# Layer-0 input stage on eight cores: tiles 0 and 1 normalised and multiplied before the other tiles' statistics

**Trace summary.** The page is one execution under the profiler, slowest core; times in us unless marked ns, Lnnn a source line. Parts: engine busy times, 40 slices in busy tenths (PEclk is TensorE's granted clock), DMA queues, the critical chain, the costliest instruction groups (busy, mean ns, idle before and its releaser), DMA issues.

```text
span 195.0 us, 4499 instructions; the slowest of 8 cores (192.4 to 195.0 us)
## 1 busy us (share of the span) xinstructions
PE 172.9 (89%) x1678; PEld 104.5 (54%) x1678; DVE 158.7 (81%) x352; ACT 102.2 (52%) x236; POOL 106.2 (54%) x105
## 2 busy tenths in 40 slices
PE   7179697899999999999999899979799987999974
PEld 2046573344545444345655455755445766888663
DVE  6475979986978777569788878799999999886894
ACT  2024789878898876277574723422405321435451
POOL 5152812059999999970555338822656774613110
PEclk9966999999999999999999999999999999999999
DMA  3839999999100000000000000220000230000001
GB/s 108 213 88 246 285 326 264 353 298 307 34 3 0 5 0 3 0 0 3 0 3 0 2 3 0 45 52 16 17 0 0 45 55 0 3 0 3 0 0 54
DMA packets 13684, 13.83 MB, mean 71 GB/s; under 512 B 5632, under 2 KB 12000, under 8 KB 13408
## 3 DMA queue, kind: packets, MB, share of 16 engines
q1 hardware_dynamic: 12960, 13.03, 23.4%
q10 hardware_dynamic: 704, 0.52, 1.3%
HBM read 12.24 MB, written 0.26 MB: 64 GB/s over the span
## 4 chain that ended last, share of the span: by engine, by line
DVE 31%; POOL 28%; PE 16%; issue 8%; ACT 1%; POOLq 0%; DVEq 0%; ACTq 0%
POOL work L1815 6%; POOL t L1813 6%; POOL t L1817 5%; PE psum L788 4%; DVE mneg L1422 2%; DVE mneg L1493 2%; DVE area L1572 2%; POOL rstd L350 2%; DVE area L1570 2%; DVE less L1609 2%; PE psum L755 2%; PE psum L939 2%; POOL area L1822 2%; PE psum L723 2%; DVE area L1592 2%
## 5 line engine op out<-in xcount | busy, mean ns | idle before, releaser
L1219 ACT ACTIVATE area<-psum 128x320 f32<-128x320 f32 (+1 forms) x96 | 42.2, 496 | 14.1 <-PE psum L710 12.8
L1493 DVE TENSOR_REDUCE mneg<-psum 128x1 f16<-128x1024 f32 x31 | 37.1, 1221 | 9.5 <-PE psum L670 9.4
L710 PE MATMUL psum<-area 128*128 128x320 f16 (+1 forms) x96 | 27.9, 330 | 0.7 <-ACT area L1219 0.4
L723 PE MATMUL psum<-area 128*32 128x160 f32 (+1 forms) x512 | 22.3, 292 | 0.3 <-DVE thr L1435 0.3
L670 PE MATMUL psum<-area 128*128 128x512 f16 x62 | 18.5, 381 | 0.2 <-DVE mneg L1422 0.2
L1830 POOL TENSOR_TENSOR area<-area 128x512 f32<-128x512 f32 (+1 forms) x11 | 14.1, 1283 | 7.1 <-DVE area L1550 7.0
L723 PEld LDWEIGHTS psum<-area 128*32 128x32 f32 x512 | 12.7, 109 | 9.6 <-issue 5.9
L710 PEld LDWEIGHTS psum<-area 128*128 128x128 f16 x96 | 8.9, 97 | 15.8 <-ACT area L1219 8.4
L1813 POOL TENSOR_SCALAR t<-area,thr 128x1408 f16<-128x1408 f32 (+2 forms) x4 | 12.1, 3032 | 9.6 <-DVE thr L1435 9.5
L348 POOL TENSOR_SCALAR rstd<-mv 128x1 f32<-128x1 f32 (+2 forms) x12 | 2.8, 234 | 24.6 <-DVE mv L341 24.6
L904 PE MATMUL psum<-wo_s,area 128*128 128x256 f32 x64 | 15.1, 381 | 0.2 <-ACT area L1264 0.2
(11 more groups left out here) (142 smaller groups left out, 411.8 us busy)
## 6 DMA issues: line engine op xcount, KB each, us to landing
area<-f1w SPq DMA_DIRECT2D x2, 1024.0 KB, 15.0
wq_s<-wq SPq DMA_DIRECT2D x1, 2048.0 KB, 12.3
wo_s<-wo SPq DMA_DIRECT2D x1, 2048.0 KB, 16.8
area<-w SPq DMA_DIRECT2D x2, 704.0 KB, 7.9
area<-x_in SPq DMA_DIRECT2D x4, 256.0 KB, 7.6
area<-vals SPq DMA_DIRECT2D x32, 32.0 KB, 1.9
area<-w SPq DMA_DIRECT2D x1, 640.0 KB, 10.7
wk_s<-wk SPq DMA_DIRECT2D x1, 512.0 KB, 8.5
```

The lines of the kernel that those rows point to most:

```text
L710: MM(bank(score_bank(step, part))[:, 0:heads * group_size(step)], KT[:, j, kt * P:(kt + 1) * P], q, start=True, stop=True).then_inc(st_rea ...
L723: last = MM(psum[QD * h:QD * h + QD, 7, 0:n], V0[:, kt, GJ[r][1], :], prob0[:, step % PR, h * n:(h + 1) * n], start=(kt == 0), stop=(kt == ...
L1219: act.activation(prob0[:, step % PR, part * n:(part + 1) * n], bank(score_bank(step, part))[:, 0:n], ACT.Exp, scale=float(D0) ** -0.5).the ...
L1493: dve.tensor_reduce(mneg[:, which:which + 1], psum[:, b:b + 2, :], AX.XY, ALU.max, negate=True).then_inc(max_done, 1)
```

**Starting point.**

| | before |
|---|---|
| time, median of 3 runs | 196.35 us (195.87 to 196.37) |
| the profiled execution | 196.84 us, span of its slowest core 195.0 us |
| spans of the cores | 192.4 to 195.0 us |
| mean granted TensorE clock of the cores | 0.982 to 0.991 |
| busy, slowest core: PE / DVE / ACT / POOL | 172.9 / 158.7 / 102.2 / 106.2 us |

**Task.**

```python
x = L0_attn_hidden_states                      # (2, 1024, 256)
x = x + _L0_attn_ref(_layernorm(x), Wq, Wk, Wv, Wo)
x = x + _L0_ffn_ref(_layernorm(x), w1, w2, w3)  # weights quantised to -1, 0, 1 by the mean of |w|
x = x + _L1_attn_ref(_layernorm(x), wq, wk, wv, wo)
x = x + _L1_ffn_ref(_layernorm(x), w1, b1, w2, b2)

def _L0_attn_ref(h, Wq, Wk, Wv, Wo):           # 16 heads, 4 key heads, head size 16
    q, k, v = h @ Wq, h @ Wk, h @ Wv
    q, k = _apply_rope(q), _apply_rope(k)
    attn = softmax(q @ k.T / 4)
    return (attn @ v) @ Wo
```

**Patch.** Four things are altered. In all engines' programs the order of the input stage is another: the statistics of tiles 0 and 1 are followed at once by their norm, transposition and product, before the statistics of tiles 2 to 7, and the later tiles are interleaved differently. `ln_pow` takes tiles 0 to 4 one at a time and 5 to 7 together, so `mhalf` is wider. The wait for the qkv weights has a semaphore of its own, apart from that of the two rotary tables; `qkv0` and the first weight loads of the SyncE queue wait for the weights alone, `rope0` for the tables. PE multiplies zeros while it waits for the input: 6 + 2 + 1 products around the first two transpositions. Besides, the memset of `wo0_s` stands behind the last norm of the input tiles on DVE instead of at its start.

```diff
@@ -149,7 +149,7 @@
         stats = sb("stats", [P, NLN, 6])
         mv = sb("mv", [P, NLN, 2])
         rstd = sb("rstd", [P, NLN])
-        mhalf = sb("mhalf", [P, 2])
+        mhalf = sb("mhalf", [P, 4])
         xhi = sb("xhi", [P, KC, SO], F16)
         xlo = sb("xlo", [P, KC, SO], F16)
         KT1 = sb("KT1", [P, GP1, SO])
@@ -220,7 +220,8 @@
 
         xk_loaded = [sem(f"xk_loaded{i}") for i in range(4)]
         ident_loaded = sem("ident_loaded")
-        loaded = sem("loaded")
+        wqkv0_loaded = sem("wqkv0_loaded")
+        tables0_loaded = sem("tables0_loaded")
         rawt_loaded = sem("rawt_loaded")
         rawu_loaded = sem("rawu_loaded")
         x_loaded = sem("x_loaded")
@@ -542,7 +543,7 @@
                                      x_in[2 * i * P:2 * (i + 1) * P, :].rearrange("(t p) d -> p t d", p=P)))
             for i in range(4):
                 e.wait_ge(xk_loaded[i], 16)
-            e.wait_ge(loaded, 16 * 3)
+            e.wait_ge(wqkv0_loaded, 16)
             loads(rawt_loaded,
                   (raw1.rearrange("p (k f) -> p k f", k=KC), w1.rearrange("(k p) f -> p k f", p=P)),
                   (raw2.rearrange("p (k f) -> p k f", k=KC), w2.rearrange("(k p) f -> p k f", p=P)),
@@ -943,29 +944,36 @@
 
 
 
-            for n in range(3):
-                turn_keys(n)
+            keep_warm(6, 7)
+            turn_keys(0)
+            keep_warm(2, 7)
+            turn_keys(1)
+            keep_warm(1, 7)
             qkv0(0)
             qkv0(1)
+            turn_keys(2)
             turn_keys(3)
+            qkv0(2)
             turn_keys(4)
-            qkv0(2)
             qkv0(3)
-            turn_keys(5)
-            for n in range(2):
-                turn_qk(n)
-                qkv0(n + 4)
-            turn_keys(6)
-            turn_keys(7)
-            for n in range(2, 4):
-                turn_qk(n)
-                qkv0(n + 4)
-            for n in range(2):
-                turn_qk(n + 4)
-                first_half(n)
-            for n in range(2, 4):
-                first_half(n)
-                turn_qk(n + 4)
+            qkv0(4)
+            turn_qk(0)
+            turn_qk(1)
+            for n in range(5, 8):
+                turn_keys(n)
+            turn_qk(2)
+            qkv0(5)
+            turn_qk(3)
+            qkv0(6)
+            turn_qk(4)
+            first_half(0)
+            qkv0(7)
+            turn_qk(5)
+            first_half(1)
+            first_half(2)
+            turn_qk(6)
+            first_half(3)
+            turn_qk(7)
             first_half(4)
             keep_warm(2, 4)
 
@@ -1139,9 +1147,9 @@
         @block.scalar
         def _(e):
             e.dma_start(id32[:], ident).then_inc(ident_loaded, 16)
-            for dst, src in ((wqkv0_s[:], wqkv0.rearrange("(k p) f -> p k f", p=P)),
-                             (c0[:].rearrange("p t c -> p (t c)"), cos0), (s0[:].rearrange("p t c -> p (t c)"), sin0)):
-                e.dma_start(dst, src).then_inc(loaded, 16)
+            e.dma_start(wqkv0_s[:], wqkv0.rearrange("(k p) f -> p k f", p=P)).then_inc(wqkv0_loaded, 16)
+            for dst, src in ((c0[:].rearrange("p t c -> p (t c)"), cos0), (s0[:].rearrange("p t c -> p (t c)"), sin0)):
+                e.dma_start(dst, src).then_inc(tables0_loaded, 16)
 
 
             sums = ((P, raw1), (P, raw2), (P, raw3[:, 0:5 * DM]), (64, raw3[0:64, 5 * DM:]), (P, raw4), (P, raw5))
@@ -1271,34 +1279,34 @@
                 act.activation(hid[:, n % NFR, 0:P], bank(up1_bank(t, f))[:, 0:P], ACT.Gelu, bias=b1c[:, f:f + 1]).then_inc(gate_done, 1)
 
 
-            for n in range(3):
-                move_keys(n)
+            move_keys(0)
+            move_keys(1)
             move_qkv(0)
             move_qkv(1)
+            move_keys(2)
+            qk_high(0)
             move_keys(3)
-            qk_high(0)
+            move_qkv(2)
+            qk_high(1)
             move_keys(4)
-            for n in range(1, 3):
-                move_qkv(n + 1)
-                qk_high(n)
+            move_qkv(3)
+            qk_high(2)
             move_qb(0)
             move_qkv(4)
             qk_high(3)
-            move_keys(5)
+            qk_high(4)
             move_qb(1)
-            move_keys(6)
-            move_keys(7)
+            for n in range(5, 8):
+                move_keys(n)
+            move_qkv(5)
             move_qb(2)
-            move_qkv(5)
-            qk_high(4)
             move_qkv(6)
+            qk_high(5)
             weight_sum(0)
-            qk_high(5)
+            move_qkv(7)
             qk_high(6)
-            move_qkv(7)
-            weight_sum(1)
             qk_high(7)
-            for n in range(2, 6):
+            for n in range(1, 6):
                 weight_sum(n)
 
             row(0)
@@ -1424,7 +1432,6 @@
 
             dve.memset(ones[:], 1.0).then_inc(ones_done, 1)
             dve.memset(QTf[TW:P, :].bitcast(U32), 0).then_inc(q_zeroed, 1)
-            dve.memset(wo0_s[:], 0.0).then_inc(wo0_zeroed, 1)
 
             def thresholds():
 
@@ -1441,7 +1448,7 @@
 
             def rope0(u):
                 if u == 0:
-                    e.wait_ge(loaded, 16 * 3)
+                    e.wait_ge(tables0_loaded, 16 * 2)
                 e.wait_ge(v0_out, u + 1)
                 if u >= QR:
                     e.wait_ge(hi_done, u - QR + 1)
@@ -1617,37 +1624,45 @@
                 residual(4, t, bank(4 + t)[:, 0:DM], xd_res)
 
 
-            for n in range(4):
+            for n in range(2):
                 key_stats(n)
-            for n in range(3):
+            for n in range(2):
                 ln_norm(e, 0, n)
-            for n in range(4, 8):
+            for n in range(2, 5):
                 key_stats(n)
+            rope0(0)
+            ln_norm(e, 0, 2)
             ln_norm(e, 0, 3)
+            rope0(1)
             ln_norm(e, 0, 4)
-            rope0(0)
-            rope0(1)
-            ln_norm(e, 0, 5)
-            for n in range(2, 4):
-                ln_norm(e, 0, n + 4)
-                rope0(n)
+            key_stats(5)
+            rope0(2)
+            key_stats(6)
             move_qa(0)
             move_k(0)
+            key_stats(7)
+            rope0(3)
             rope0(4)
-            for n in range(1, 3):
-                move_qa(n)
-                move_k(n)
-            for n in range(3, 5):
-                rope0(n + 2)
-                move_k(n)
+            move_qa(1)
+            move_k(1)
+            for n in range(5, 8):
+                ln_norm(e, 0, n)
+            dve.memset(wo0_s[:], 0.0).then_inc(wo0_zeroed, 1)
+            rope0(5)
+            move_qa(2)
+            move_k(2)
+            rope0(6)
+            move_k(3)
             first_half_max(0)
             rope0(7)
-            for n in range(1, 3):
-                move_k(n + 4)
-                first_half_max(n)
+            move_k(4)
+            first_half_max(1)
+            move_k(5)
+            first_half_max(2)
             first_half_max(3)
+            move_k(6)
+            first_half_max(4)
             move_k(7)
-            first_half_max(4)
 
             for n in range(7):
                 empty(n)
@@ -1781,12 +1796,10 @@
 
             pool.memset(KT[TW:P, :, :].bitcast(U32), 0x3C003C00).then_inc(k_filled, 1)
             e.wait_ge(k_filled, 1)
-            ln_pow(e, 0, 0, 2)
-            ln_pow(e, 0, 2, 2)
-            ln_pow(e, 0, 4, 2)
             e.wait_ge(ident_loaded, 16)
             pool.tensor_copy(id16[:], id32[:]).then_inc(id16_done, 1)
-            ln_pow(e, 0, 6, 2)
+            for n in range(5):
+                ln_pow(e, 0, n)
 
             def qk_low(u):
 
@@ -1835,7 +1848,10 @@
                 pool.tensor_tensor(x[:, t, :], x[:, t, :], b2r[:], ALU.add).then_inc(b2_done, 1)
 
 
-            for n in range(8):
+            qk_low(0)
+            qk_low(1)
+            ln_pow(e, 0, 5, 3)
+            for n in range(2, 8):
                 qk_low(n)
 
             ternary(0)
```

**Outcome.** Change in run time: +4.8%.

| | before | after |
|---|---|---|
| time, median of 4 runs | 196.11 us (195.69 to 196.37) | 205.93 us (205.88 to 206.01) |
| ratio | | 1.048, 95% interval 1.0461 to 1.050 |
| profiled execution: time / longest span | 196.84 / 195.0 us | 206.01 / 204.2 us |
| mean granted TensorE clock of the cores | 0.982 to 0.991 | 0.941 to 0.950 |
| slowest core: first row maximum over 1024 columns | 37.14 us | 46.35 us |

What follows compares the result with a forecast made beforehand. The prediction took weight sums on ScalarE and row maxima on VectorE to end the input stage, with POOL's series and attention following rigidly. A shift of 5 - 0.9 - about 1.7 = 2.4 us gave 196.35 - 2.4 = 193.9 us, range 192.3 to 195.8.

Steps and rivals of the forecast that it cites:

- The early lead: Input stage: first norm some 2.5 us earlier, zero products holding the clock save up to 3.4 more; third tile 4 to 5 earlier.
- the third term: Way to the thresholds: about 1.7 us of the early tiles' 5 us lost to waits such as POOL steps and weight sums.
- the sum on ScalarE: ScalarE, late input stage: first weight sum, needing weights from DMA, now stands ahead of the last tile's bank move; within about 1.7 us.
- the 0.9 us for the memset: VectorE, input stage: the memset of 0.91 us, before in idle time, now stands in its chain and takes 0.9 us of lead.
- The way to the other side: End of input stage: last tiles held up, row maxima no earlier, thresholds 0.9 us later, time 197.3 us; chance of slower 0.07.
- The three suspects: Last input tiles: last norms, memset and the sum waiting for its weights hold them up, making the thresholds 0.9 us later.
- What ends the stage: Input stage: weight sums on ScalarE and row maxima on VectorE end it, close together; nearly all of a 2.4 us shift reaches the end.

**Why the prediction was wrong.**

**The outcome.** Forecast were 193.9 us (192.3 to 195.8) and a chance of 0.83 for faster; measured were 205.93 us, 4.8% slower than before.

**The main cause is the place of seven moves in VectorE's list (the turned keys of tiles 2 to 7 and the turned queries of tile 2).** The clock comes second. In the changed order VectorE moves the turned keys of tiles 2, 3 and 4 only after the rotary steps of tiles 5, 6 and 7, and those of tiles 5, 6 and 7 only after row maxima, where the kernel before had each move one place or more earlier. A rotary step or a maximum waits for a product of TensorE, the next transposition on TensorE waits for the move, and the next product stands behind that transposition. TensorE, ScalarE and VectorE then work one after another. From the transposition of tile 3 to that of tile 7 it took 11.6 us instead of 4.5. With nothing altered but the order of these moves, put back as early as before, the kernel took 197.94 us instead of 205.93: 8.0 of the 9.8 us. The loop has a second half in the same diff, since TensorE's products of tiles 5 to 7 also stand one transposition later than before. Whether these alone, put back, would cure it as well was not tried.

**The clock made it larger.** TensorE idled for 2.13 us before 21.86 us, waiting for the norm of tile 5, the granted clock fell to 0.50 (1.2 of 2.4 GHz) at 21.7 to 23.2 us on all cores, and under the laps it stayed there until 42 to 45.8 us. When zero products held it at full speed on one core, the five transpositions still took 9.1 us there, so the order alone adds 4.6 us to the 4.5 of before and the clock 2.5. Filling the one idle stretch with ten zero products without touching the order gave 204.87 us: the clock fell at 25 to 28 us instead, with no wait of TensorE above 1.62 us behind them. With the stretch filled and the moves put back the kernel took 195.92 us, with the moves alone 197.94, so behind a sound order the idle stretch costs 2.0 us. The Trainium skill, in "TensorE: Matmul & The Clock Gate", section "HAM oscillation — how this bites in real kernels", tells of a kernel whose clock drops again and again since short groups of matmuls alternate with waits for loads. Here the waits are for VectorE. In the changed kernel the clock dropped once and stayed at 0.50 under groups of 1.2 to 2.0 us with waits of 0.8 to 1.6 us between them; with only the moves of tiles 2 to 4 put earlier it dropped twice, at 22.4 to 24.4 and at 32.6 to 34.6 us.

**The early lead was right.** The prediction put 4 to 5 us on an earlier first norm and a held clock. The norm of tile 0 came at 6.86 instead of 9.76 us, eight matmuls took 2.74 instead of 5.33 us, and tile 1 was 5.5 us ahead at its transposition. One figure under it was misread: the 1.90 us of the kernel before were not eight matmuls of the same form but four of 384 columns and four of 128 (tile 3 has no queries), so what the clock could save there was 5.33 - 2.74 = 2.6 us and not 3.4.

**The step that failed was the third term, "about 1.7 us of such waits" on the way to the thresholds.** It was a guess from busy shares: VectorE at 4.97 of 5 us and ScalarE at 4.82 between 30 and 35 us before the change. Such shares tell how full the engines are in the old order, and nothing of how the new lists mesh. The waits in fact ate the lead of 5.5 us and 9.2 us more, 14.7 us in place of 1.7. In the window from 25 to 30 us VectorE was busy for 1.07 of 5 us. The diff had the fault in plain sight: every line that waits for TensorE in VectorE's new list had to be held against the place of the transposition that it delays in TensorE's list, and I only thought of the sum on ScalarE and of the memset. Even there I was wrong twice. The first sum stood ahead of the last tile's bank move before the change too. And the 0.9 us for the memset were not due: in the changed kernel VectorE idles for 3.06 us right behind it.

**The way to the other side was named right and sized wrong.** It was said that late row maxima could push the thresholds back by 0.9 us, to 197.3 us. They did come late, by 9.2 us. The three suspects given for it were the last norms, the memset and the sum. None is the main cause, for all three stand in the kernel of 197.94 us. But the last norms do cost: the 2.13 us for which TensorE sits idle are its wait for the norm of tile 5, and they are followed by the fall of the clock that costs 2.0 us behind a sound order. The memset and the sum show no such wait behind them: in the changed kernel VectorE and ScalarE then wait for TensorE, for 3.06 and 1.70 us.

**What ends the stage was right.** The weight sums and the row maxima lie close together, and from the first quantisation step to the end of the span it is 153.6 us before and after, so that a shift of that step reaches the end whole.

**Even with a sound order the lead would not have reached the end.** With the moves put back and the idle stretch filled, the kernel is 0.26% faster than before (ratio 0.9974, interval 0.9958 to 0.999), about half a microsecond and less than the spread of its own ten executions (195.58 to 196.50). On the slowest cores tile 1 is there 4.9 us ahead and tile 2 only 2.3, since TensorE's new list puts the input transpositions of tiles 5 to 7, and the wait for their norms, between them. The maxima are then 1.45 us early, and the last weight sum, which ends at 37.09 instead of 37.51 us, holds the totals. What is left helps only cores that before ran long at the low clock, as the slowest did for 6.8 us: on four cores that ran 3.4 us at it, the first quantisation step came at 38.8 to 39.2 us before the change, earlier than on any core of the mended kernel (39.62 to 40.44).

**What to carry to other kernels.**

When a diff reorders in-order engine lists, draw the loop: for each operation that another engine waits for, look at what stands directly ahead of it in its list and ask whether that waits, by way of the other engines, for the very thing being released. One place too late turns a pipeline into a lap per tile, and the profile shows it as several engines half idle with the same releaser at equal distances. A low clock in such a stretch is in part a symptom: here it lasted 20 to 24 us with the laps and under 7 us without them, and zero products brought back only 1.1 of the 9.8 us in the idle stretch alone, and 2.5 in three more waits too. And before a lead is credited, look for what the new order puts between the early work and the late (here the norms of tiles 5 to 7), and for the second condition of the stage's end (here the weight sums), for each caps what the lead can bring.

**What the runs showed of the hardware.**

How little idleness brings the clock down, and how long it can then stay down, I had not expected. In the changed kernel the clock fell within 1.1 us behind a wait of 2.1 us, on every core. With ten zero products in that wait, TensorE was busy from 16.3 to 24.3 us (core 0) but for one wait of 0.20 us, and the clock still fell, at 25 to 28 us: on some cores during the first lap's wait of 1.62 us, on the others within the lap that followed. With all seven moves put back too, it never fell in the stage. Once down, it came back within 7 us where only the order was mended, and took 20 to 24 us in the changed kernel, where TensorE did the same work in laps.

With zero products in that stretch and in the next three waits the time stayed 2 us above what the stage gave. On three of the eight cores the span behind the first quantisation step was 155.1, 155.4 and 155.9 instead of 153.6 us, and what was longer was the end: on the slowest core VectorE finished its last operation at 197.39 us and the span ended at 201.8, 4.4 us later, where core 1 of the same execution took 2.2 us (197.51 to 199.7). The two final transfers took 2.9 us to land (median) on the slowest core and 2.5 and 2.6 on the other two, against 1.7 or 1.8 us on the other cores. That kernel is the one with the longest TensorE program, and its page counts 14 packets on the instruction queue where the page of the changed kernel counts 13. Whether that has to do with it, no run shows.
